# The output of a four-layer block: eight 128 KB stores from three queues in place of four of 128 KB and two of 256 KB from two

**Trace summary.** How to read it: one execution, slowest core, us unless ns; L and a number is a source line. 1 busy time by engine, 2 the same in 40 slices (tenths; PEclk the granted TensorE clock), 3 DMA queues, 4 the chain that set the end, 5 groups by cost and what they waited for, 6 DMA issues and landing times.

```text
span 88.7 us, 1355 instructions
## 1 busy us (share of the span) xinstructions
PE 82.8 (93%) x454; PEld 63.0 (71%) x454; DVE 65.6 (74%) x152; ACT 49.4 (56%) x95; POOL 34.6 (39%) x51
## 2 busy tenths in 40 slices
PE   6989999999999999999999999999998999998920
PEld 2322857687487788889898999998965978565710
DVE  5977993894695974999386758886599997687730
ACT  4253250895266399996894949810026554571850
POOL 6902346598207005902969542900032015020400
PEclk9999999999999999999999999999999999999999
DMA  2899000000000000000000000000000000000075
GB/s 51 304 398 381 18 0 0 0 0 0 0 4 7 0 0 0 0 0 0 7 4 0 0 0 0 0 0 7 0 0 0 0 0 0 0 4 0 0 257 216
DMA packets 2278, 3.68 MB, mean 41 GB/s; under 512 B 224, under 2 KB 1632, under 8 KB 2272
## 3 DMA queue, kind: packets, MB, share of 16 engines
q1 hardware_dynamic: 1984, 3.18, 9.8%
q10 hardware_dynamic: 288, 0.42, 1.5%
HBM read 2.55 MB, written 1.05 MB: 41 GB/s over the span
## 4 chain that ended last, share of the span: by engine, by line
PE 78%; DVE 7%; DMA 5%; ACT 4%; issue 2%; DVEq 0%; ACTq 0%
PE ps L1125 13%; PE ps L1206 10%; PE ps L1092 9%; PE ps L1107 8%; PE ps L950 6%; DMA pa<-in_pack_a 5%; PE ps L1084 4%; PE ps L993 3%; PE ps L994 3%; PE ps L999 3%; PE ps L983 2%; PE ps L939 2%; PE ps L1041 2%; DVE bn_st L809 2%; PE ps L972 2%
## 5 line engine op out<-in xcount | busy, mean ns | idle before, releaser
L760 DVE TENSOR_REDUCE nmx<-ps 128x1 f32<-128x1024 f32 x8 | 9.8, 1222 | 5.3 <-PE ps L1092 5.2
L543 ACT CAST et_h<-ps 128x512 fp32r<-128x512 f32 x16 | 8.6, 589 | 3.5 <-PE ps L1107 2.9
L644 DVE TENSOR_TENSOR et_l<-ps,et_h 128x512 fp32r<-128x512 f32 x16 | 10.2, 681 | 0.4 <-ACT et_h L543 0.4
L537 ACT ACTIVATE ex<-ps,nmx 128x1024 f32<-128x1024 f32 x8 | 9.1, 1132 | 0.0
L1107 PE MATMUL ps<-ident,ex 128*128 128x128 f32 x64 | 8.4, 274 | 0.0
L931 PE MATMUL ps<-const-bfloat16-1.0 128*128 128x512 bf16 x22 | 7.4, 479 | 0.8 <-PEq L1315 0.8
L1107 PEld LDWEIGHTS ps<-ident,ex 128*128 128x128 f32 x64 | 7.3, 140 | 1.0 <-issue 0.2
L428 POOL TENSOR_TENSOR v<-x_sb,z 128x512 f32<-128x512 f32 x4 | 5.2, 1302 | 5.1 <-ACT x_sb L549 5.0
L1084 PE MATMUL ps<-p_h,t_h 128*128 128x512 f32 x16 | 6.6, 414 | 0.0
L1092 PE MATMUL ps<-p_h,t_l 128*128 128x512 f32 x16 | 6.4, 400 | 0.0
L1092 PE MATMUL ps<-p_l,t_h 128*128 128x512 f32 x16 | 6.3, 395 | 0.0
(11 more groups left out here) (216 smaller groups left out, 203.2 us busy)
## 6 DMA issues: line engine op xcount, KB each, us to landing
x_sb<-in_x SPq DMA_DIRECT2D x2, 512.0 KB, 4.5
out<-z SPq DMA_DIRECT2D x4, 128.0 KB, 2.0
w2t_sb<-in_w2t SPq DMA_DIRECT2D x1, 384.0 KB, 5.5
w3t_sb<-in_w3t SPq DMA_DIRECT2D x1, 384.0 KB, 5.8
wz_in_sb<-in_wz3t SPq DMA_DIRECT2D x1, 256.0 KB, 6.0
out<-z SPq DMA_DIRECT2D x1, 256.0 KB, 2.6
out<-z ACTq DMA_DIRECT2D x1, 256.0 KB, 2.8
pb<-in_pack_b SPq DMA_DIRECT2D x1, 164.0 KB, 4.9
```

What stands on the lines that cost most here:

```text
L537: nc.scalar.activation(ex[:, i % 2, :], pair(SCORE[i]), ACT.Exp, bias=nmx[:, i:i + 1], accum_out=rsum[:, i:i + 1]).then_inc(ex_done, 1)
L543: nc.scalar.copy(et_h[:, b * HT:(b + 1) * HT, ms(i)], bank(TRANS + b).rearrange("p (j n) -> p j n", j=HT)).then_inc(eth_ready, 1)
L644: return nc.vector.tensor_tensor(dst, src, as32(high), ALU.subtract)
L760: nc.vector.tensor_reduce(nmx[:, i:i + 1], pair(SCORE[i]), axis=AX.X, op=ALU.max, negate=True).then_inc(mx_done, 1)
```

**Old kernel.**

| what | value |
|---|---|
| time, median of 3 runs | 90.78 us (90.71 to 90.98) |
| the profiled execution's own time | 90.49 us |
| its span in the profile | 88.7 us |
| busy PE / DVE / ACT / POOL | 82.8 / 65.6 / 49.4 / 34.6 us |
| HBM written | 1.05 MB |
| granted TensorE clock | 1.00 |

**Reference program.**

```python
def _L3_conv_ref(x, Wt, Wp, Wg, Wz, gn_w, gn_b):
    t, p, g = (einsum('oc,bchw->bohw', W, x) for W in (Wt, Wp, Wg))
    y = _rbf_kernel(t, p, g)          # att = three sums over p_taylor * g; y = polynomial in t
    z = jnp.einsum('oc,bchw->bohw', Wz, y)
    mu = jnp.mean(z, axis=(1, 2, 3), keepdims=True)
    var = jnp.mean((z - mu) ** 2, axis=(1, 2, 3), keepdims=True)
    zn = (z - mu) * jax.lax.rsqrt(var + EPS)
    return zn * gn_w[None, :, None, None] + gn_b[None, :, None, None] + x

x = _L0_conv_ref(x, L0_conv_mask, L0_conv_w1, L0_conv_w2, L0_conv_w3)   # grouped convolutions, 1x256x32x32
x = _L1_conv_ref(x, L1_conv_W_down)                                     # normalise, project down and up
x = _L2_conv_ref(x, L2_conv_Wt, L2_conv_Wp, L2_conv_Wg, L2_conv_Wz, L2_conv_gamma, L2_conv_beta)  # attention, batch norm
x = _L3_conv_ref(x, L3_conv_Wt, L3_conv_Wp, L3_conv_Wg, L3_conv_Wz, L3_conv_gn_w, L3_conv_gn_b)
return x
```

**Modification.** The two 256 KB stores become four of 128 KB. GpSimd's queue issues two stores, block 0 quarter 1 and block 1 quarter 1, after GpSimd's last computation, each with a semaphore of its own. SyncE issues five, in the order VectorE's piece 1, VectorE's piece 3, ScalarE's piece 1, ScalarE's piece 2, VectorE's piece 5. ScalarE issues its third piece alone. SyncE waits at the end for six stores as before, and then for GpSimd's two. The computation is the same.

```diff
--- before.py
+++ after.py
@@ -285,6 +285,7 @@
         identr_ready, gnw_ready, wz3g_ready, wz3s_ready = (
             sem(s) for s in ("identr_ready", "gnw_ready", "wz3g_ready", "wz3s_ready"))
         gnwm_done, gb_done, gnb_done, xg_ready = sem("gnwm_done"), sem("gb_done"), sem("gnb_done"), sem("xg_ready")
+        out_pool = [sem(f"out_pool{n}") for n in range(2)]
         zc_done, lane_done, o_dve, o_act, out_done = (sem(s) for s in ("zc_done", "lane_done", "o_dve", "o_act", "out_done"))
         Z_ORDER, ZA_ORDER, STATS_ORDER = (0, 2, 1, 3), (2, 1, 3), (0, 2, 3, 1)
         ACT_Z, POOL_Z = (0, 3), (2, 1)
@@ -333,16 +334,17 @@
 
             sp.wait_ge(o_dve, 1)
             sp.dma_start(out[ms(0), qs(0)], o_sb[:, 0, qs(0)]).then_inc(out_done, 16)
-            sp.wait_ge(o_dve, 2)
-            sp.dma_start(out[ms(0), qs(1)], o_sb[:, 0, qs(1)]).then_inc(out_done, 16)
             sp.wait_ge(o_dve, 3)
             sp.dma_start(out[ms(1), qs(0)], o_sb[:, 1, qs(0)]).then_inc(out_done, 16)
-            sp.wait_ge(o_dve, 4)
-            sp.dma_start(out[ms(1), qs(1)], o_sb[:, 1, qs(1)]).then_inc(out_done, 16)
+            sp.wait_ge(o_act, 1)
+            sp.dma_start(out[ms(0), qs(3)], o_sb[:, 0, qs(3)]).then_inc(out_done, 16)
+            sp.wait_ge(o_act, 2)
+            sp.dma_start(out[ms(1), qs(2)], o_sb[:, 1, qs(2)]).then_inc(out_done, 16)
             sp.wait_ge(o_dve, 5)
-            sp.wait_ge(o_act, 1)
-            sp.dma_start(out[ms(0), hs(1)], o_sb[:, 0, hs(1)]).then_inc(out_done, 16)
+            sp.dma_start(out[ms(0), qs(2)], o_sb[:, 0, qs(2)]).then_inc(out_done, 16)
             sp.wait_ge(out_done, 6 * 16)
+            for n in range(2):
+                sp.wait_ge(out_pool[n], 16)
 
 
         @block.gpsimd
@@ -458,6 +460,11 @@
             pool.wait_ge(wz3g_ready, 1)
             nc.gpsimd.tensor_scalar(wz3s[:, :], wz3g[:, :], gn_rs[:, 0:1], 0.0, ALU.mult, ALU.add).then_inc(wz3s_ready, 1)
 
+            pool.wait_ge(o_dve, 2)
+            pool.dma_start(out[ms(0), qs(1)], o_sb[:, 0, qs(1)]).then_inc(out_pool[0], 16)
+            pool.wait_ge(o_dve, 4)
+            pool.dma_start(out[ms(1), qs(1)], o_sb[:, 1, qs(1)]).then_inc(out_pool[1], 16)
+
 
         @block.scalar
         def _(act):
@@ -621,7 +628,7 @@
                 act.wait_ge(lane_done, n + 1)
                 nc.scalar.activation(o_sb[:, m, c], lane_at(n), ACT.Identity, bias=gn_b[:, m:m + 1]).then_inc(o_act, 1)
             act.wait_ge(o_act, len(OUT_ACT))
-            act.dma_start(out[ms(1), hs(1)], o_sb[:, 1, hs(1)]).then_inc(out_done, 16)
+            act.dma_start(out[ms(1), qs(3)], o_sb[:, 1, qs(3)]).then_inc(out_done, 16)
 
 
         @block.vector
```

**Effect.** New time over old: 1.0074, so slower.

| what | before | after |
|---|---|---|
| time, median of 6 runs each | 90.74 us (90.62 to 90.98) | 91.39 us (91.23 to 91.8) |
| ratio | | 1.0074, 95% interval 1.005 to 1.0097 |
| the profiled execution's own time | 90.49 us | 91.34 us |
| its span | 88.7 us | 89.5 us |

What follows compares the result with a forecast made beforehand. The prediction took the kernel's end to be bound by its output, with DMA engines already full. It gave the landing gain nothing and added 0.2 us to 90.78, predicting 91.0 us, between 90.4 and 91.9.

Steps and rivals of the forecast that it cites:

- the direction: Whole kernel: predicted 91.0 us; chances slower 0.44, within 0.3% 0.27, faster 0.29.
- the engines would idle early: Start of output: GpSimd's stores reach engines some 0.5 us later than SyncE's did; draining the backlog eats most of 0.4 us.
- the step by which a slow first GpSimd store sets the end: End of kernel: a first GpSimd store needing a microsecond or more would land last and set the end by itself.
- The landing gain: Last stores: 128 KB lands in 2.0 us against 2.6 to 2.8, end at 87.85 instead of 88.25, 0.4 us won.
- the argument of full engines: End of output: the landing gain needs idle DMA engines, but they are full (share 0.98).
- Short rows: Last 524 KB, all in small packets: about 333 GB/s against 381, 1.57 us in place of 1.38, 0.2 us lost.
- the sum of +0.2 us: Whole kernel: with the landing gain ruled out by full engines, the time is 90.78 + 0.2 us.
- SyncE's fourth and fifth issues: SyncE's output stores: fourth starts near 85.36, fifth near 85.85, 0.4 us later than its last one before.
- The bound behind the forecast: SyncE's output stores: the third of five can start no earlier than its fourth did before, at 84.87.

**Why the direction was right and the size wrong.**

**The main cause.** The kernel became slower by 0.65 us (ratio 1.0074, 1.005 to 1.0097), and the larger part came from cutting the last two 256 KB stores into four of 128 KB. Four kernels whose stores all have rows of 1 KB show it. With six stores from SyncE and ScalarE the time was 90.72 us (ratio to the kernel before 0.9992); with two of them moved to GpSimd, 91.13 us (1.0031); with the last two cut into four instead, and no GpSimd store, 91.21 us (1.0062); with both, which is the change, 1.0074. So the cut cost 0.64 us without GpSimd's stores and 0.39 us with them, each give or take some 0.3 us. GpSimd's stores cost 0.35 us without the cut, and with it 0.11 us, which is not clear of the noise.

Counted from the first output packet, the change moved the last packet from 3.50 to 3.96 us and the last landing from 3.94 to 4.57. In these two profiles the parts come out otherwise: about 0.34 us of the 0.64 are idle DMA engines, most of them behind the first store, 0.11 us are slower packets, and 0.18 us lie between the last packet and the landing. It is one profile of each, so the sizes here go by the timed runs, and how the two accounts fit together is open.

**What the split consists of.** One thing shows in all eight profiles (the two kernels and six variants of them). The last landing followed the last packet by 0.62 to 0.69 us in the three kernels that end on a 128 KB store, by 0.35 to 0.44 us in the five that end on a 256 KB store, 0.2 us or so more. Among the large ones it made no difference whether SyncE's or ScalarE's landed last. It is not the size alone: GpSimd's stores, 128 KB each and announced on semaphores of their own, landed 0.36 to 0.62 us after their last packets. Why the last small store completes later is open.

That the last stores also go out later is not shown to cost time. In the change SyncE issues one store per 0.49 us or so, and its fifth went out 2.16 us after its first, where the last issue of before came 1.94 us after; the last packet came 0.12 us later than with merged stores. But in the kernel with eight stores and none by GpSimd, SyncE's seventh went out 2.83 us after its first, and still the engines were idle no longer than before (0.55 us against 0.53) and the last packet came no later than with six stores in short rows (3.64 us against 3.67). With SyncE's last 256 KB store held back half a microsecond by a small load the kernel took 90.96 us (1.002, 0.9997 to 1.0042), and the DMA engines ran partly dry (shares 0.16 and 0.43 for 0.4 us), so that run doesn't settle it. So about 0.2 us of the 0.39 to 0.64 us has a place in the profiles, the later completion, and the rest is not located: the eight stores without GpSimd lost 0.56 us in the timed runs, and their one profile has the last landing 0.32 us later.

**GpSimd's part.** The prediction supposed that GpSimd's stores might reach the DMA engines 0.5 us later than SyncE's, that the engines would idle early, and that a first GpSimd store needing a microsecond or more would end the kernel. The idling is there: shares of 0.08 and 0.07 from 85.0 to 85.4, since the second piece's first packet moved 1.82 us after the piece was ready. With SyncE before it was about 0.86 us (ready at 83.88, issued at 83.90, 0.84 from an issue to its first packet). So GpSimd's store was about 1 us later than SyncE's would have been, twice what was supposed. Still GpSimd's stores did not land last; they landed at 87.1 and 87.9, and the end was at 89.2. So the step by which a slow first GpSimd store sets the end failed. GpSimd's stores with the last two stores left at 256 KB cost 0.24 us (ratio 1.0026, 0.9995 to 1.0057). This and the 0.56 us of the eight stores without GpSimd add up to more than the whole by their medians, though within the noise they may also just add up. If the difference is real, a likely reason, argued and not tested, is that SyncE's queue is two issues longer without GpSimd, so that GpSimd's stores spare some of what the split costs while they let the engines idle early.

The Trainium skill, page "DMA: Bandwidth & Descriptors", table under Specifications, gives about 1 us to the first byte on GpSimd's path and 0.6 us on that of SyncE and ScalarE. The order agrees with the trace, but the measured times, 1.51 us from the start of GpSimd's issue to its first packet and 0.84 us from SyncE's, are longer, and they decide.

**The landing gain.** The prediction took 2.0 us for a last 128 KB store, from early stores of before, found 0.4 us to win by it, and then set this gain to nothing because the DMA engines were full. Measured: 3.3 us for SyncE's last store and 3.2 for ScalarE's, longer than the 2.6 and 2.8 of the 256 KB ones. So nothing was won, as the argument of full engines had it, although the engines fill only later: from 85.5 to 86.0, right after the last issues of before, the share was 0.80. The step that failed is that the term stood at nothing: cutting the last stores cost 0.39 to 0.64 us. The time to landing of a store is no property of its size: it also holds the wait for the bytes ahead of it (ScalarE's last store moved its first packet 1.35 us after its issue, the first store of the output 0.85 us after), and all 1.05 MB have to move whichever store carries them. The Trainium skill, page "Perfetto Trace Analysis", section "DMA Optimizations", ties the gain of splitting transfers to DMA engines that are otherwise idle; the share of 0.98 from 87.0 to 87.5 in the kernel before is the other case, and the trace agrees.

**Short rows.** The prediction's 0.2 us came from 333 GB/s with short rows against 381, for the last 524 KB. The profiles bear out a slower rate: the second half of the output took 1.59 to 1.65 us in the kernels whose stores all have 1 KB rows, and 1.46 to 1.48 us in the two whose last stores have 2 KB rows and no extra transfer. But the time doesn't show the term: with six stores and short rows in the last two the kernel took 90.72 us, ratio 0.9992 (0.9972 to 1.0012), so at most 0.11 us. So the sum of +0.2 us had its sign from a term that was barely there, and that the time rose as forecast is in part luck. What made the +0.65 us was not in the sum: it had nothing for what cutting the last stores costs, and no number for the engines' idling behind the first store, which was only to eat a landing gain that the same sum set to nothing.

**SyncE's queue.** The prediction had SyncE's fourth and fifth issues near 85.36 and 85.85 (from 84.87 these are steps of 0.49 us, from issue to issue; the 0.45 us that it names as an issue's length would give 85.32 and 85.77). They came at 85.40 and 85.89, but with an output that started 0.22 us later, so counted from there they came 0.18 us earlier than forecast. The bound behind the forecast, that SyncE's third of five stores starts no earlier than its fourth did before, did not hold: the third, whose piece ScalarE had ready at 84.83, started at 84.92, which is 1.19 us after SyncE's first store where the fourth of before came 1.36 us after its first. That the times agree is luck; that SyncE's last store goes out later held.

**What to carry to other kernels.**

Where the DMA engines are full to the end, cutting the last stores smaller wins nothing by itself, and here it cost 0.39 to 0.64 us: look at when the last packet ends and how long after it the last landing comes, not at the time to landing of an early store. Feed the engines first from the queue that answers fastest, since every gap after the first store has to be made good by engines that will be full later. Before a store goes to another engine's queue, measure the time from a ready piece to its first packet on that queue. And where a change has two parts, time each with and without the other: the single profiles here put the two parts in another order of size than the timed runs.

**What the runs showed of the hardware that was not expected.**

- The last landing came 0.62 to 0.69 us after the last packet when the last store had 128 KB, and 0.35 to 0.44 us when it had 256 KB, on SyncE's queue as well as on ScalarE's for the large ones (eight profiles, one each). GpSimd's 128 KB stores landed 0.36 to 0.62 us after theirs, so that the size does not tell it alone.
- GpSimd's store of 128x256 fp32 was recorded as 0.79 us for its first and 0.56 us for its second, against 0.34 to 0.45 for SyncE's, and moved its first packet 0.73 us after the end of the first record. Its packets are larger: 4 KB each, where SyncE's and ScalarE's are one row.
- A packet of 1 KB took 47 to 48 ns, one of 2 KB 84 to 86 ns and one of 4 KB 187 to 189 ns on average in the eight profiles: 2 KB packets took the least time per byte, and GpSimd's 4 KB packets about as much per byte as those of 1 KB.
